# Two-layer cross-attention: both batches of a job weighed as one sequence, the first batch's heads copied two exponentials later

## What was changed

The two calls of `attend` (one for each batch) become one, which numbers the bursts of both batches through (k; half is the number of one batch) and writes the order out by hand. The bursts of scores and the weighs alternate in groups of mostly three; in layer 0 bursts 4 and 5 (the first of batch 1) stand ahead of weigh 3 (the last of batch 0), in layer 1 bursts 8 to 10 stand ahead of weighs 6 and 7. In layer 1 weigh 0 moves behind the turning of the maxima and the MLP product. On ScalarE the copy of batch 0's heads moves behind the first two exponentials of batch 1. The number and shape of all instructions stay as they are, and so do the order in which PSUM banks are taken and the number of probs buffers.

```diff
-            def attend(j, b):
+            def attend(j):
                 n = sources(j)
-                cols = slice(b * P, b * P + P)
-                pe.wait_ge(max_stacked[b], 16 * (j + 1))
-                def shifted(i):            # as below, one burst of batch b
-                def weigh(i):              # as below, one burst of batch b
-                last = QUADS * n
-                for i in range(0, last, 2):
-                    if b == 0 and i == max_turn(j):
-                        turn_max(j, 1)
-                        if j > 1 and (n == 1 or j + 1 < JOBS):
-                            mlp_down(j - 2, 2 if n == 1 else 3)
-                    shifted(i)
-                    shifted(i + 1)
-                    if b == 1 and i == 2 and j > 1 and n == 1:
-                        mlp_down(j - 2, 3)
-                    for k in (i - LAG, i - LAG + 1):
-                        if k >= 0:
-                            weigh(k)
-                for k in range(last - LAG, last):
-                    weigh(k)
+                half = QUADS * n
+                def shifted(first, last):
+                    for k in range(first, last):
+                        b, i = k // half, k % half
+                        if i == 0:
+                            pe.wait_ge(max_stacked[b], 16 * (j + 1))
+                        quad, s = i // n, i % n
+                        cols = slice(b * P, b * P + P)
+                        bank, full = take_bank("ST", j, b, i)
+                        ...
+                def weigh(first, last):
+                    for k in range(first, last):
+                        b, i = k // half, k % half
+                        quad, s = i // n, i % n
+                        wait_drained(pe, "ST", j, b, i)
+                        if i == 0:
+                            if b == 0:
+                                wait_drained(pe, "V", j, n - 1)
+                            if 2 * j + b > 0:
+                                pe.wait_ge(o_drained, 2 * j + b)
+                        ...
+                if n == 1:
+                    shifted(0, 2)
+                    turn_max(j, 1)
+                    shifted(2, 4)
+                    if j > 1:
+                        mlp_down(j - 2, 2)
+                    weigh(0, 3)
+                    shifted(4, 6)
+                    weigh(3, 4)
+                    shifted(6, 8)
+                    if j > 1:
+                        mlp_down(j - 2, 3)
+                    weigh(4, 8)
+                else:
+                    shifted(0, 4)
+                    turn_max(j, 1)
+                    shifted(4, 5)
+                    if j + 1 < JOBS:
+                        mlp_down(j - 2, 3)
+                    weigh(0, 3)
+                    shifted(5, 8)
+                    weigh(3, 6)
+                    shifted(8, 11)
+                    weigh(6, 8)
+                    shifted(11, 13)
+                    weigh(8, 11)
+                    shifted(13, 16)
+                    weigh(11, 16)
@@ TensorE's program
-                attend(j, 0)
-                attend(j, 1)
+                attend(j)
@@ ScalarE's program (exponentials(j, b, first, last) does bursts first to last - 1)
-                exponentials(j, 0)
+                exponentials(j, 0, 0, QUADS * sources(j))
                 if j == 2:
                     weights_hi(FIRST_L1, FIRST_L1 + 2)
+                exponentials(j, 1, 0, 2)
                 take_heads(j, 0)
-                exponentials(j, 1)
+                exponentials(j, 1, 2, QUADS * sources(j))
                 take_heads(j, 1)
```

More of the change, by code:

```diff
@@ L30 @@
 PT_RING = 4
-LAG = 3
 WQ, WK, WV, WO = range(4)
@@ L485, in turn_max @@
                 pe.transpose(bank[0:H, 0:P], neg_max[:, b, :], ident_sb[:]).then_inc(full, 1)
-            def attend(j, b):
+            def attend(j):
                 n = sources(j)
-                cols = slice(b * P, b * P + P)
-                pe.wait_ge(max_stacked[b], 16 * (j + 1))
-                def shifted(i):
[L494 to L500, removed]
-                def weigh(i):
[L503 to L518, removed]
-                last = QUADS * n
-                for i in range(0, last, 2):
-                    if b == 0 and i == max_turn(j):
-                        turn_max(j, 1)
-                        if j > 1 and (n == 1 or j + 1 < JOBS):
-                            mlp_down(j - 2, 2 if n == 1 else 3)
-                    shifted(i)
-                    shifted(i + 1)
-                    if b == 1 and i == 2 and j > 1 and n == 1:
-                        mlp_down(j - 2, 3)
-                    for k in (i - LAG, i - LAG + 1):
-                        if k >= 0:
-                            weigh(k)
-                for k in range(last - LAG, last):
-                    weigh(k)
@@ new lines, in attend @@
+                half = QUADS * n
[7 more added lines that the diff above has]
+                        bank, full = take_bank("ST", j, b, i)
+                        for q in range(2):
+                            p = 2 * (quad % 2) + q
+                            mm = pe.matmul(bank[:, q * T:q * T + T], k_stack[0:MAX_ROW + 1, 0 if s else ctx_slot(j), p, quad // 2, cols],
+                                           q_stack[0:MAX_ROW + 1, p, :, quad // 2, cols], start=True, stop=True)
+                        mm.then_inc(full, 1)
@@ new lines, in weigh @@
+                def weigh(first, last):
[8 more added lines that the diff above has]
+                                pe.wait_ge(o_drained, 2 * j + b)
+                        slot = exp_number[j, b, i] % PT_RING
+                        for h in range(4):
+                            mm = pe.matmul(o_bank[32 * h:32 * h + 32, quad * P:quad * P + P],
+                                           v_ones[:, b, s, 4 * quad + h, :], probs[:, slot, h * P:h * P + P],
+                                           start=s == 0, stop=s == n - 1)
+                        if i == half - 1:
+                            mm.then_inc(o_full, 1)
+                        else:
+                            mm.then_inc(probs_used, 1)
@@ L732, in value_copy, with exponentials @@
                                      ACT.Copy).then_inc(drained("V", j, s), 1)
-            def exponentials(j, b):
-                n = sources(j)
-                for i in range(QUADS * n):
+            def exponentials(j, b, first, last):
+                for i in range(first, last):
                     bank = wait_full(act, "ST", j, b, i)
```

## The computation

```python
# layer 0: x attends to the context; layer 1: the result attends to context + itself
q = (norm(x) @ q_w + q_b)                      # 16 heads of 16
k, v = src @ k_w + k_b, src @ v_w + v_b
attn = softmax(where(mask, q k^T * scale, -inf))
hidden = (attn @ v) @ out_w + out_b + residual
y = gelu(norm(hidden) @ w1 + b1) @ w2 + b2     # 256 -> 1024 -> 256
return hidden + y                              # layer 1: y + out_b2 + residual of the block
```

## Where the time went without the edit

| | before |
|---|---|
| median of 3 runs | 321.54 us (317.64 to 322.16) |
| profiled execution | 322.24 us, span 320.3 us |
| TensorE busy (PE) | 281.5 us, 88% |
| VectorE busy (DVE) | 218.8 us, 68% |
| ScalarE busy (ACT) | 184.8 us, 58% |
| GpSimd busy (POOL) | 107.4 us, 34% |
| chain that ended last | PE 57%, DVE 14%, ACT 12%, issue 9%, DMA 3% |
| of it: exponentials L746 / weighing L512 / shifted scores L498 | 6% / 5% / 4% |

### Profiler output for the unedited kernel

The page is one execution under the profiler, slowest core; times in us unless marked ns, Lnnn a source line. Parts: engine busy times, 40 slices in busy tenths (PEclk is TensorE's granted clock), DMA queues, the critical chain, the costliest instruction groups (busy, mean ns, idle before and its releaser), DMA issues.

```text
span 320.3 us, 7012 instructions
## 1 busy us (share of the span) xinstructions
PE 281.5 (88%) x2640; PEld 254.7 (80%) x2640; DVE 218.8 (68%) x425; ACT 184.8 (58%) x355; POOL 107.4 (34%) x137
## 2 busy tenths in 40 slices
PE   1638866989999899999999999999999999899695
PEld 0628736968997899899987998789987899769584
DVE  4896666787659747854992479995896358834542
ACT  2596453366387737764668548685647733773331
POOL 7030422160157317241441334594442501410300
PEclk9985797587999999999999999999999999999999
DMA  6963039413751485376122910349103470010000
GB/s 144 292 164 126 16 88 201 129 38 85 172 172 38 108 192 196 70 175 156 36 67 46 243 48 34 85 118 231 34 17 88 117 213 2 4 35 0 28 7 33
DMA packets 18528, 32.38 MB, mean 101 GB/s; under 512 B 4914, under 2 KB 7610, under 8 KB 18490
## 3 DMA queue, kind: packets, MB, share of 16 engines
q1 hardware_dynamic: 16352, 28.98, 34.5%
q0 software_dynamic: 1824, 2.81, 3.5%
q10 hardware_dynamic: 320, 0.16, 0.6%
HBM read 10.19 MB, written 1.05 MB: 35 GB/s over the span
## 4 chain that ended last, share of the span: by engine, by line
PE 57%; DVE 14%; ACT 12%; issue 9%; DMA 3%; POOL 2%; SPq 0%; ACTq 0%; DVEq 0%; POOLq 0%
PE bank L386 26%; PE mlp_bank L386 12%; ACT probs L746 6%; DVE neg_max L946 6%; PE bank L478 5%; PE o_bank L512 5%; PE bank L498 4%; PE bank L423 3%; PE bank L541 2%; DMA w_raw<-weights 2%; DMA q_stack<-neg_maxT 2%; ACT w_hi L660 1%; DVE k_lo L932 1%; DVE hid_hi L1012 1%; ACT gelu_raw L766 1%
## 5 line engine op out<-in xcount | busy, mean ns | idle before, releaser
L946 DVE TENSOR_REDUCE neg_max<-bank 128x2 f32<-128x512 f32 (+1 forms) x96 | 59.8, 682 | 14.4 <-PE bank L478 14.0
L766 ACT ACTIVATE gelu_raw<-bank,vec 128x256 f32<-128x256 f32 x64 | 27.0, 472 | 57.3 <-PE bank L386 56.8
L478 PE MATMUL bank<-k_stack,q_stack 97*128 97x128 f32 (+1 forms) x256 | 40.1, 306 | 4.6 <-DVE q_stack L1043 2.1
L478 PEld LDWEIGHTS bank<-k_stack,q_stack 97*128 97x128 f32 x256 | 36.4, 215 | 5.7 <-issue 4.7
L386 PE MATMUL mlp_bank<-w_hi,hid_hi 128*128 128x256 f32 x128 | 37.6, 294 | 3.1 <-DVE hid_lo L1014 3.1
L386 PE MATMUL bank<-y_hi,w_hi 128*128 128x256 f32 x128 | 37.7, 294 | 1.4 <-DVE y_lo L909 1.4
L386 PE MATMUL bank<-y_hi,w_lo 128*128 128x256 f32 x128 | 36.3, 284 | 0.0
L386 PE MATMUL bank<-y_lo,w_hi 128*128 128x256 f32 x128 | 36.3, 284 | 0.0
L386 PE MATMUL mlp_bank<-w_lo,hid_hi 128*128 128x256 f32 x128 | 36.2, 282 | 0.0
L386 PE MATMUL mlp_bank<-w_hi,hid_lo 128*128 128x256 f32 x128 | 36.1, 282 | 0.0
L512 PE MATMUL o_bank<-probs,v_ones 128*32 128x128 f32 x768 | 33.2, 289 | 3.1 <-ACT probs L746 1.9
(11 more groups left out here) (115 smaller groups left out, 718.1 us busy)
## 6 DMA issues: line engine op xcount, KB each, us to landing
q_stack<-q_hi SPq DMA_DIRECT2D x56, 128.0 KB, 2.9
w_raw<-weights SPq DMA_DIRECT2D x24, 256.0 KB, 5.0
k_stack<-k_hi SPq DMA_DIRECT2D x72, 64.0 KB, 2.0
q_stack<-q_lo SPq DMA_DIRECT2D x28, 128.0 KB, 3.0
ctx_raw<-ctxT SPq DMA_DIRECT2D x8, 256.0 KB, 3.0
k_stack<-k_lo SPq DMA_DIRECT2D x32, 64.0 KB, 2.3
x_sb<-x SPq DMA_DIRECT2D x4, 256.0 KB, 5.1
k_stack<-k_hi POOLq DMA_DIRECT2D x16, 64.0 KB, 2.6
```

The lines of the kernel that those rows point to most:

```text
L478: mm = pe.matmul(bank[:, at:at + n * P], q_stack[rows_, p, e, c, cols], k_stack[rows_, slots, p, c, cols], start=True, stop=True)
L766: nc.scalar.activation(gelu_raw[:, i % 2, f, :], bank[:, f * T:f * T + T], ACT.Gelu_apprx_tanh, bias=col(layer(j), V_FCB, 2 * i + f)).then ...
L946: nc.vector.tensor_reduce(neg_max[:, b, first:first + 2 * heads - 1:2], bank[:].rearrange("p (h n) -> p h n", h=heads), AX.X, ALU.max, neg ...
```

## Forecast, written ahead of the run

TensorE and ScalarE were taken to share the limit in each job's attention. Layer 1 saves 0.54 x 4 + 0.2 x 3 = 2.8 us, 2.5 counted, layer 0 near 0: 321.5 - 2.5 = 319.0 us, 8 in 10 between 315.5 and 322.5.

## Timing with the edit

Run time went up by 3.0%.

| | before | changed |
|---|---|---|
| median | 320.7 us (317.64 to 322.16, 4 runs) | 329.39 us (328.45 to 332.08, 4 runs) |
| profiled execution | 322.24 us, span 320.3 us | 328.45 us, span 326.4 us |
| PE busy | 281.5 us | 281.3 us |
| PE idle (span less busy) | 38.8 us | 45.1 us |

The changed kernel takes 1.030 times as long (95% interval 1.020 to 1.040). The prediction was 319.0 us, range 315.5 to 322.5. Every engine does the same work; TensorE stands idle 6.3 us longer.

What follows compares the result with a forecast made beforehand.

Steps and rivals of the forecast that it cites:

- ScalarE's wait behind the MLP product in jobs 4 to 6 stays: Layer 1, jobs 4 to 6: ScalarE's 1.25 us wait after four exponentials remains, the fifth needing weigh 0's probs buffer.
- fewer changes between kinds of matmul: TensorE in jobs 4 to 6: switching less often between the two kinds of matmul saves 0.2 us per job.
- the gap of 0.54 us on ScalarE: Between the batches, layer 1: the 0.54 us of ScalarE's 1.04 us gap beyond the copy goes, in four jobs.
- The gain where the row is early: Passage between the batches in layer 1: 0.54 us less in each job, counted for four jobs.
- Layer 0 "near 0": Layer 0's four jobs: about 0.5 us more in two, about 0.4 us less in the other two, net near 0.
- The direction for the jobs with a late row: Two layer 0 jobs with late DMA: the copy, formerly hidden in the wait, comes in the open, about 0.5 us more each.
- the other two would gain 0.4 each: The two layer 0 jobs where the DMA is not late: about 0.4 us less in each.
- The strongest way to the slow side: Row of maxima late in all eight jobs, each losing 0.5 us hidden copy and 0.4 us waiting: 7 us more, 328.7 us.

## Looking back

### Why the prediction was wrong

The change was to take 2.5 us off and it put 8.7 us on in the medians, 6.1 us in the profiled spans. The main cause is that TensorE ran its matmuls in the order written, and the change wrote bursts of scores that could not start yet ahead of work that could. In the last job two weighs whose exponentials ended at 286.29 us ran only at 288.00, behind a burst that waited until 287.09. There are two kinds of such bursts. Each was put back by itself, and both together; the sizes below are in the attention stretch of a job, from its first exponential to its last copy of heads, whose sum over the eight jobs rose by 5.9 us.

- **Scores ahead of the MLP product (2.9 us in the four jobs that it touches).** I said that ScalarE's wait behind the MLP product in jobs 4 to 6 stays, and only counted fewer changes between kinds of matmul, 0.2 us better for each. The step that I left out: the burst now ahead of the product takes a PSUM bank of the ring of six, the one that the next job's keys were in, and VectorE still reads it for `k_lo`. Before, the product's 12 matmuls (about 1.4 us) ran in that time. In the changed kernel TensorE stood 3.4 us in six such waits, in the kernel before 1.0 us in two (jobs 0 and 1, which have no product); the four new ones are 1.16 us in job 2 and 0.42 in each of jobs 4 to 6. With only the product put back ahead of the scores, the stretches fell by 0.92 us in job 2 and 0.60 to 0.70 in jobs 4 to 6, and the kernel was 1.017 times as long as before instead of 1.030. The 0.2 us better didn't come either: with nothing left of the change but bursts and weighs in threes, jobs 4 to 6 were 0.1 us longer than before.
- **The passage between the batches.** I took the gap of 0.54 us on ScalarE as won in all four jobs of layer 1, by a sum in which the row of maxima is always there. In the last job the DMA is in the row that I showed (0.20 us, ended by it), and I put it at nothing. There it was just in time: the row landed 4.25 us after the first exponential, and the bursts that need it began at 4.47. In the changed kernel they were ready to begin at 3.66 (so they do when they don't need the row), and the row landed at 4.84. They began at 4.88, 1.22 us late, about half of it because they were moved ahead (4.25 would have been 0.6 us late) and half because the row came 0.59 us later, at a time when a packet of instructions ran beside it (last section). TensorE stood 1.16 us, with the last weighs of batch 0 and the copy of its heads behind it. The other three such waits, all in layer 0, are 0.74 to 0.92 us. With the second batch's bursts freed of the row of maxima the last job's stretch fell by the same 1.22 us, from 10.70 to 9.48, under the 9.71 of before, job 3's from 7.74 to 6.74, and the kernel from 1.030 to 1.010 times before. With the passage put back as it was, the kernel took 1.014 times before and the stretches 2.61 us less; this sum comes from jobs 0 to 2, and part of it is the clock. In jobs 3 to 7, at full clock, what the jobs with a late row gain by it (0.25 and 0.58 us) the others lose again.
- **The gain where the row is early** was right in sign and mis-sized: 0.54 us a job forecast, 0.27 to 0.30 measured in jobs 4 to 6. Of the gap, 0.22 us came back before the second batch's first exponential, which starts 0.73 us after the last one and not 0.51: its scores come only behind three weighs. Another 0.07 us went before the copy in its new place.
- **Layer 0 "near 0"** was wrong: its four jobs lost 1.41, 0.46, 0.90 and 0.40 us. The direction for the jobs with a late row was right (0.5 forecast). Job 3, at full clock, lost 0.40 with a wait of 0.92 us. Job 0 lost 1.41 with the same wait, and there the granted clock, 1.00 before, was 0.50 from 38.2 us on, 0.4 us after the wait had begun. That the other two would gain 0.4 each was not right: one of them also had its row late (0.74 us of wait), and the other had the wait on `k_lo` (1.16 us).
- **The strongest way to the slow side** named the late row of maxima in every job, 328.7 us. The time came near it, 329.4 us, but by luck: the row was waited for in four jobs of eight, and the wait on `k_lo`, which I didn't have, and in layer 0 probably the clock made up the rest. I had given slower by over 2% a chance of 0.05.

That nothing else is behind it: with the product, the passage and weigh 0 put back and only the alternation in threes left, the kernel took 0.997 times the time of before (0.993 to 1.001), and the stretches 74.6 us against 73.8.

The Trainium skill, "PSUM — Partial Sum Buffer", section "Engine vs sequencer instructions", says that on TensorE a load of weights may overlap running matmuls, while matmuls start and complete in program order. By that rule a burst that waits holds up all matmuls that follow, and the trace agrees: it is what the two weighs of the last job show.

The late copy alone is a trap of its own. Put into the kernel before, it cost 5.0 us of stretch and 1.024 times the time, since TensorE then stands for the copy (1.04 us in the last job) and the four probs buffers are freed late. In the changed kernel, putting it back early made jobs 4 to 6 longer by 0.93 to 0.95 us and the time no shorter (1.030 times before). It pays only together with scores that are ahead, and those only where the row of maxima is there in time.

Of the difference between 8.7 us in the medians (interval 6.3 to 12.8) and 6.1 us in the spans, 2.5 us is the choice of the profiled executions: the one of before, 322.24 us, was 1.5 us above its median, the one of the changed kernel, 328.45 us, 0.9 us below. How much of the loss is the clock stays open. The mean granted clock was 0.926 to 0.948 in the runs of the changed kernel and 0.934 to 0.968 in the runs of before that the experiments were compared with. In job 0 the clock fell to 0.50 around the wait for the row in all three kernels in which that wait was 0.90 to 0.92 us (as changed, with the product put back, with the copy put back early), and stayed at 1.00 through the job's attention in the five others, where it was 0.34 us at most. That the wait brings the clock down was not isolated.

### What to carry to other kernels

Before moving work of an in-order engine ahead, list for each moved piece what it waits for (its data, and the buffer that it writes into) and when that arrives in the trace; a wait that now ends just in time becomes a longer one once it is asked for earlier, and work that stood before it may now stand behind it. Independent matmuls do most good where TensorE would otherwise wait for a buffer that another engine still holds. A rotating set of banks makes such dependences by position alone, so moving one burst past another group changes whose drain it waits for.

### What the runs showed of the hardware

The small DMA of the row of maxima (8 KB, issued by GpSimd) landed 1.7 us after its issue in the median and 3.4 us at most in the changed kernel. Where it landed late, a packet of an instruction queue ran at the same time. In the last job of the changed kernel, from 283.5 to 287.5 us, and in that of the kernel with only the copy put back early, from 284.8 to 288.5 us (upper line: packets, MB, share of the 16 engines; lower line: size and us from issue to landing):

```profile
q8 instruction: 1, 0.02, 1.6%
...
q_stack<-neg_maxT POOLq DMA_DIRECT2D x1, 8.0 KB, 3.4
```

```profile
q8 instruction: 1, 0.02, 1.8%
...
q_stack<-neg_maxT POOLq DMA_DIRECT2D x1, 8.0 KB, 1.7
```

Both issued the row 1.40 us after the first exponential, and both have one packet of 16 KB on the instruction queue q8, which takes about 1 us. In the first it ran from 1.20 to 2.26 us after the row's issue, and the row's last packet ended at 2.34; in the second it began at 1.41 us, when the row's packets had ended at 1.28. The last job repeats this in all eight profiles: in six the instruction packet overlapped the row's packets, and the row's last packet ended 0.05 to 0.08 us after it, the row landing 2.4 to 3.5 us after issue; in two it came after them, and the row landed at 1.7. Over all 128 transfers of such rows in the eight profiles, the 24 that overlapped a packet of an instruction queue (q8 or q14) landed 2.4 to 3.9 us after issue, the other 104 after 1.6 to 2.2 us. This answers why the row, issued at 1.40 us in the changed kernel and at 1.88 before, landed later all the same: in the six profiles with an overlap it landed 1.0 to 1.2 us after the instruction packet had ended, wherever that was. No run moved such a packet by itself, so the tie rests on these coincidences in time; and with one profile of each kernel it is not shown whether a kernel's packets fall at the same place in every execution.

The granted clock fell by half in places of layer 0 that differ from kernel to kernel (in the changed kernel 0.50 from 40 to 44 us, in the kernel before 1.00 there and 0.50 from 72 to 76), so single stretches of layer 0 differ by 1 to 2 us between profiles beyond what the order of the instructions explains:

```profile
40.00:44.00 4.00, 4.00 (x47) 2.92 (x48) 1.94 (x9) 2.94 (x6) 0.72 (x1) 0.50 0.43 104
```

(columns: window, its us, busy us of PE, PEld, DVE, ACT and POOL with their counts, granted clock, DMA share, GB/s; the changed kernel). Ahead of this stretch TensorE had waited 0.92 us for the row of maxima, until 38.74 us. 0.50 is the lower of the clock's two levels, 1.2 GHz against 2.4.
